# Squares, first value groups and bias products placed differently in a fused attention kernel

## The diff under test

- ScalarE squares all three later query quarters, each right behind its main part; VectorE squared the first of them before.
- The order of the first scores (s, by number of exponentials they feed) and value projections (v) was s1 v1 v2 s2 v3 s5; it is s1 v1 s3 v2 s4 v3 s6, and scores run further ahead in two more steps.
- The products of the table's tail are made in run 0, steps 4 to 11, 4 products a step, and copied out by VectorE at its end; those of the table's head are made in run 1, steps 4 to 11, in halves of 96 columns, 4 products a step.
- In the last bias step one wide product replaces four of the eight narrow ones.

```diff
-            pe.wait_ge(s_sqd, 1)
-            pe.wait_ge(s_sqa, 2)
+            pe.wait_ge(s_sqa, NQ - 1)
...
+BIAS_EARLY = range(4, 12)
...
-            def bias_product(j, bk):
+            def bias_tail(j, bk):
+
+                if j == 0:
+                    pe.wait_ge(s_vd, 3)
+                    pe.wait_ge(s_vback, 1)
+                    pe.wait_ge(s_tab, 48)
+                kind, first = divmod(j, 4)
+                for n in range(4 * first, 4 * first + 4):
+                    part = bk[32 * (n % 4):32 * (n % 4) + 32, :]
+                    if kind == 0:
+                        last = T_.matmul(part[:, TABLE_HEAD:2 * P], V[:, n, E - 32:E], table_tail[:, :, n], start=(n < 4), stop=(n >= C - 4))
+                    else:
+                        last = T_.matmul(part[:, 2 * P:2 * P + E], table_tail[:, 2 * P - 1 - TABLE_HEAD:2 * P - TABLE_HEAD, n].to_broadcast([P, 32]), V[:, n, :],
+                                         start=(n < 4), stop=(n >= C - 4))
...
+            def bias_head(j, bk):
...
+                half, first = divmod(j, 4)
+                at = slice(TABLE_HEAD // 2 * half, TABLE_HEAD // 2 * (half + 1))
+                for n in range(4 * first, 4 * first + 4):
+                    last = T_.matmul(bk[32 * (n % 4):32 * (n % 4) + 32, at], V[:, n, E - 32:E], table_head[:, at, n], start=(n < 4), stop=(n >= C - 4))
...
+                    rest = corr[:, 3:6, :].rearrange("p a d -> p (a d)").unsqueeze(1).to_broadcast([P, NQ, 3 * D0])
+                    T_.matmul(bk[:, 0:NQ * 3 * D0], flip[:, NQ, :], rest, start=True, stop=False)
                     for g in range(NQ):
-                        at = bk[:, 3 * D0 * g:3 * D0 * (g + 1)]
-                        T_.matmul(at, flip[:, g, :], corr[:, 0:3, :].rearrange("p a d -> p (a d)"), start=True, stop=False)
-                        last = T_.matmul(at, flip[:, NQ, :], corr[:, 3:6, :].rearrange("p a d -> p (a d)"), start=False, stop=True)
+                        last = T_.matmul(bk[:, 3 * D0 * g:3 * D0 * (g + 1)], flip[:, g, :], corr[:, 0:3, :].rearrange("p a d -> p (a d)"), start=False, stop=(g == NQ - 1))
...
-                scores_until(1)
-                if scores_first:
-                    values_of(1)
-                    values_of(2)
-                scores_until(2)
-                if scores_first:
-                    values_of(3)
-                scores_until(5)
+                for ahead, g in ((1, 1), (3, 2), (4, 3), (6, None)):
+                    scores_until(ahead)
+                    if scores_first and g:
+                        values_of(g)
...
-                        scores_until(2 * v + 2)
+                        scores_until({2: 8, 3: 9}.get(v, 2 * v + 2))
...
+                    if r == BIAS_RUN - 1 and step in BIAS_EARLY:
+                        bias_tail(BIAS_EARLY.index(step), CARRY_BANK(r))
                     if r == BIAS_RUN and step >= BIAS_FROM:
-                        bias_product(step - BIAS_FROM, CARRY_BANK(r))
+                        bias_head(step - BIAS_FROM, CARRY_BANK(r))
...
-                if n >= NQ + 2:
+                if n >= EARLY_PARTS:
                     act.wait_ge(s_main, n + 1)
                     A.activation(squares[:, n, :], later_q[:, BANK * (n - EARLY_PARTS):BANK * (n - EARLY_PARTS + 1)], ACT.Square).then_inc(s_sqa, 1)
...
-                if n == EARLY_PARTS:
-                    q1 = later_q[:, 0:BANK]
-                    v.tensor_tensor(squares[:, n, :], q1, q1, ALU.mult).then_inc(s_sqd, 1)
```

More of the change, by code:

```diff
@@ L42 @@
 BIAS_RUN, BIAS_FROM, BIAS_STEPS = 1, 4, (7, 9)
-BIAS_ROUNDS = tuple(((0, j),) for j in range(4)) + tuple(((kind, j), (kind, j + 1)) for kind in (1, 2) for j in (0, 2))
+BIAS_EARLY = range(4, 12)
 TABLE_HEAD = 192
@@ L339, in four_blocks @@
         s_main, s_warm = sem("main_part_ready"), sem("warm_operand_ready")
-        s_sqp, s_sqd, s_sqa = sem("squares_by_pool"), sem("squares_by_dve"), sem("squares_by_act")
+        s_sqp, s_sqa = sem("squares_by_pool"), sem("squares_by_act")
         s_vp = sem("values_projected")
@@ L564, in loop_loads @@
                     if i == FIRST_WEIGHTS:
-                        sp.wait_ge(s_bias, 1)
+                        sp.wait_ge(s_bias, 2)
                     if i == FIRST_WEIGHTS - 1:
@@ L799, in values @@
                     pe.wait_ge(s_va, 1)
-                if first and r in (BIAS_RUN + 1, BIAS_RUN + 2):
-                    pe.wait_ge(s_biast, 1 if r == BIAS_RUN + 1 else 3)
+                if first and BIAS_RUN <= r <= BIAS_RUN + 2:
+                    pe.wait_ge(s_biast, (1, 2, 4)[r - BIAS_RUN])
                 if first and r >= 2:
@@ L860, in turn_maxima @@
                 return last
-            def bias_product(j, bk):
+            def bias_tail(j, bk):
[11 more added lines that the diff above has]
+                                         start=(n < 4), stop=(n >= C - 4))
+                if j == 7:
+                    last.then_inc(s_bias, 1)
+            def bias_head(j, bk):
                 if j == 0:
                     pe.wait_ge(f_done, BIAS_RUN)
[L866 to L876, removed]
+                half, first = divmod(j, 4)
+                at = slice(TABLE_HEAD // 2 * half, TABLE_HEAD // 2 * (half + 1))
+                for n in range(4 * first, 4 * first + 4):
+                    last = T_.matmul(bk[32 * (n % 4):32 * (n % 4) + 32, at], V[:, n, E - 32:E], table_head[:, at, n], start=(n < 4), stop=(n >= C - 4))
                 if j == 7:
@@ L880, in bias_step @@
             def bias_step(n, bk):
-                pe.wait_ge(s_biast, n)
+                pe.wait_ge(s_biast, n + 1)
                 if n == 1:
@@ L1616, in base_but_last_head @@
                 if g == 0:
-                    dve.wait_ge(s_biast, 3)
+                    dve.wait_ge(s_biast, 4)
                     dve.wait_ge(s_w, WEIGHT_LOADS * 16)
@@ L1850, in take_bias @@
             def take_bias(n, bk):
-                dve.wait_ge(s_bias, n + 1)
-                if n == 0:
-                    v.tensor_copy(BT[:, :], bk[:, 0:2 * P + E]).then_inc(s_biast, 1)
+                dve.wait_ge(s_bias, n + 2)
+                if n < 0:
+                    v.tensor_copy(BT[:, TABLE_HEAD:], bk[:, TABLE_HEAD:2 * P + E]).then_inc(s_biast, 1)
+                elif n == 0:
+                    v.tensor_copy(BT[:, 0:TABLE_HEAD], bk[:, 0:TABLE_HEAD]).then_inc(s_biast, 1)
                 elif n == 1:
@@ L1973, in _ @@
                         dequantise()
+                    if r == BIAS_RUN - 1:
+                        take_bias(-1, CARRY_BANK(r))
                     if r == BIAS_RUN:
```

## The computation

```python
x = x + _layernorm(_L0_attn_ref(_layernorm(x), ...))    # in it:
attn = softmax(einsum('bhqd,bhkd->bhqk', q, k) * scale)
attn = attn + rel_table[clip(j - i + s - 1, 0, 2 * s - 2)]   # a bias of the distance
out = einsum('bhqk,bhkd->bhqd', attn, v)
...                                                     # three more blocks
```

## Where the time went without the edit

| | |
|---|---|
| median of 3 runs (lowest, highest) | 618.07 us (617.75, 618.68) |
| profiled execution: time, span of the slowest core | 618.07 us, 616.3 us |
| TensorE (PE) busy | 573.9 us, 93% |
| ScalarE (ACT) busy | 513.6 us, 83% |
| VectorE (DVE), GpSimd (POOL) busy | 415.9 us (67%), 41.5 us (7%) |
| all exponentials of the loop | x488, 452.1 us |
| idle of ScalarE before them, ended by scores | 10.5 us |
| product groups in run 1: 8 of 192 columns; 16 of 64; 16 of 128 | 0.67 to 0.71; 0.48; 0.44 us |
| granted TensorE clock | 0.998 to 1.000 on all cores |

### One profiled run, no edit

How to read it: one execution, slowest core, us unless ns; L and a number is a source line. 1 busy time by engine, 2 the same in 40 slices (tenths; PEclk the granted TensorE clock), 3 DMA queues, 4 the chain that set the end, 5 groups by cost and what they waited for, 6 DMA issues and landing times.

```text
span 616.3 us, 11834 instructions; the slowest of 8 cores (615.0 to 616.3 us)
## 1 busy us (share of the span) xinstructions
PE 573.9 (93%) x4539; PEld 178.9 (29%) x4543; DVE 415.9 (67%) x903; ACT 513.6 (83%) x599; POOL 41.5 (7%) x58
## 2 busy tenths in 40 slices
PE   1899999999999999999999999999999999988995
PEld 1432223222222122222212222221122244446463
DVE  5880266784648889854478984745889776569734
ACT  2779999999999999999999999999999953513243
POOL 5540100000100000001000000100000010010000
PEclk9999999999999999999999999999999999999999
DMA  8427345321112212112122121111121000000000
GB/s 233 124 75 147 98 125 167 98 65 59 58 50 68 64 55 63 54 54 61 52 55 63 54 61 56 53 52 61 54 63 57 2 2 1 2 0 2 0 4 11
DMA packets 29204, 37.31 MB, mean 61 GB/s; under 512 B 5494, under 2 KB 19062, under 8 KB 29014
## 3 DMA queue, kind: packets, MB, share of 16 engines
q1 hardware_dynamic: 28854, 36.23, 20.6%
q10 hardware_dynamic: 288, 0.26, 0.2%
HBM read 33.00 MB, written 3.47 MB: 59 GB/s over the span
## 4 chain that ended last, share of the span: by engine, by line
PE 53%; ACT 26%; issue 10%; DVE 9%; DMA 1%; POOL 1%; DVEq 0%
ACT ring L1356 24%; PE banks L788 22%; PE banks L763 12%; PE banks L629 3%; PE banks L825 2%; PE banks L853 1%; PE banks L950 1%; PE banks L957 1%; PE banks L951 1%; PE banks L650 1%; DMA ident<-in_ident 1%; DVE XF L2084 1%; PE banks L963 1%; DVE stats L1532 1%; PE banks L838 1%
## 5 line engine op out<-in xcount | busy, mean ns | idle before, releaser
L1356 ACT ACTIVATE ring<-banks 128x1024 f32<-128x1024 f32 x488 | 452.1, 1100 | 11.3 <-PE banks L763 10.5
L788 PE MATMUL banks<-ring,VAUG 128*32 128x512 f32 x1952 | 260.0, 605 | 0.2 <-issue 0.2
L763 PE MATMUL banks<-head_q,head_k 64*128 64x512 bf16 x688 | 113.0, 383 | 8.4 <-ACT ring L1356 5.6
L763 PEld LDWEIGHTS banks<-head_q,head_k 64*128 64x128 bf16 x688 | 27.1, 93 | 124.1 <-ACT ring L1356 98.4
L788 PEld LDWEIGHTS banks<-ring,VAUG 128*32 128x32 f32 x1952 | 38.5, 108 | 81.8 <-issue 68.4
L763 PE MATMUL banks<-head_k 64*128 64x512 bf16 x336 | 57.0, 383 | 3.7 <-ACT ring L1356 2.2
L1893 DVE COPY acc_sb<-banks 128x512 f32<-128x512 f32 x24 | 16.6, 690 | 39.9 <-PE banks L788 39.9
L1506 POOL TENSOR_TENSOR rstd<-spread,minus_half 128x4 f32<-128x4 f32 (+1 forms) x13 | 13.0, 1003 | 420.0 <-DVE spread L1562 309.7
L1375 ACT ACTIVATE ring<-banks 128x640 f32<-128x640 f32 x32 | 20.8, 701 | 20.7 <-PE banks L951 20.7
L1720 DVE TENSOR_REDUCE group_max<-banks 128x1 f32<-128x512 f32 x36 | 24.9, 691 | 16.1 <-PE banks L853 14.9
L763 PEld LDWEIGHTS banks<-head_k 64*128 64x128 bf16 x336 | 13.8, 93 | 59.5 <-ACT ring L1356 48.4
(11 more groups left out here) (329 smaller groups left out, 644.0 us busy)
## 6 DMA issues: line engine op xcount, KB each, us to landing
head_k<-k_parts SPq DMA_DIRECT2D x124, 96.0 KB
head_q<-q_parts SPq DMA_DIRECT2D x84, 48.0 KB
head_k<-k_parts SPq DMA_DIRECT2D x124, 32.0 KB
head_k<-q_parts SPq DMA_DIRECT2D x42, 48.0 KB
eT<-in_table SPq DMA_DIRECT2D x1, 1536.0 KB, 10.7
eT<-in_ew SPq DMA_DIRECT2D x4, 384.0 KB, 4.4
head_q<-q_low SPq DMA_DIRECT2D x84, 16.0 KB
X<-in_x SPq DMA_DIRECT2D x4, 256.0 KB, 6.7
```

The lines of the kernel that those rows point to most:

```text
L763: last = T_.matmul(banks[:, 2 * (m % 3) + y, :], safe_k[b][rows_of, first:first + P], safe_q[b][rows_of, :], start=True, stop=True)
L788: last = T_.matmul(banks[32 * j:32 * (j + 1), 6 + r % 2, part], VAUG[:, tile, h // RUN, first:first + 32], held[j // 2][:, BANK * (j % 2) ...
L1356: A.activation(ring[:, u % RING, 2 * BANK * x_:2 * BANK * (x_ + 1)].rearrange("p (a n) -> p a n", a=2), banks[:, 2 * (m % 3):2 * (m % 3) + ...
```

## On the chip

New time over old: 0.9953, so close to no change.

| | before | after |
|---|---|---|
| median (lowest, highest) of 5 runs | 618.50 us (617.75, 618.68) | 615.02 us (614.88, 616.20) |
| span of the cores of one profiled run | 615.0 to 616.3 us | 611.7 to 613.2 us |
| exponentials of the loop, busy | 452.1 us | 451.9 us |
| idle of ScalarE before them, ended by scores | 10.5 us | 8.1 us |
| TensorE busy | 573.9 us | 573.0 us |

The ratio after/before is 0.9953, 95% interval 0.9938 to 0.9967: 3.5 us faster.

What follows compares the result with a forecast made beforehand. From 33 to about 484 us the loop binds, with ScalarE's exponentials setting the pace where nothing else is in it. Gains 0.9 + 0.6 + 1.9 + 0.6 = 4.0 us gave 614.1 us, 80% range 612.6 to 616.3.

Steps and rivals of the forecast that it cites:

- The bias term in run 1: Bias products in the loop: 2.1 us over ScalarE's pace before, steps of 1.87 afterwards; a gain of 1.9 us.
- The squares: Path before the loop: VectorE's 1.64 us square goes, so the norm chain and first scores come about 0.9 us earlier.
- The wait named as next: Before the loop: once VectorE's square is gone, GpSimd's low part, ending at 27.67 us, is waited for.
- The rival: Before the loop: ScalarE's added square delays its first key copy, so first scores come no earlier; slower overall had 0.04.
- The order of the first scores: Early loop: alternating scores and value products closes most of ScalarE's gaps of 0.59 and 0.39; counted 0.6 us.
- under the pace: In run 0: steps carrying half of the short bias products (0.24 us) last 1.77 in all, below ScalarE's 1.84 per step.
- its way to end slower: Key copy holds first scores and tails starve ScalarE in run 0 before TensorE's lag is gone: 619.6 us; slower 0.04.
- The flip products: Three of eight flip products, 0.22 us from one to the next, leave a stretch where TensorE binds: 0.6 us.
- Nothing later gives it back: After the four gains: the 4.0 us sum is kept, as the loop's loads and later stages follow it.
- 16 short products: Loop before the change: four steps hold 16 short bias products of 0.48 us and last 2.01.

Runs made afterwards that it cites:

- run 0: Not a follow-up but a stretch of the loop, from first scores to first turned sum, 14 value groups: 28.76 us before, 28.58 after.
- run 2: Not a follow-up but a stretch of the loop, from second to third turned sum, 13 value groups: 25.78 us before, 25.04 after.

## Afterwards

### Why the prediction was right, and where its terms were off

The prediction was 614.1 us, in a range of 612.6 to 616.3, as a sum of four gains of 0.9, 0.6, 1.9 and 0.6 us. The kernel took 615.02 us; the side and the range hold. Of the 0.9 us between the two, 0.4 is the time before (618.50 in five runs, where the prediction had 618.07 in three); the sum of 4.0 stands against 3.5 us measured and 3.3 at the landmarks. Two terms were too large by 0.42 and 0.45 us, two too small by 0.08 and 0.13, so the total is nearer than its parts.

Words used here: a run is 12 steps of the loop (two exponentials each), and its time is taken from the products that turn one sum, which lie early in the next run, to those that turn the next; the pace of ScalarE is the 1.81 us in which it takes the two exponentials of a step when nothing holds it up (their starts are 0.904 apart); "tails" are the bias products of the table's last 64 entries and their partner set, "heads" those of its first 192.

- **Main cause: the bias products.** With them alone changed, run 1 took 22.35 us and run 2 25.04, just as in the kernel with the whole change, against 23.80 and 25.78 before: 2.18 of the 3.34 us that the landmarks show. In run 1 two things work together. With the heads put back whole and the tails left in run 0, run 1 took 23.32 us: making the heads as halves in eight steps is worth 0.98 us once the tails are gone, and moving the tails 0.47 with whole heads. A step costs ScalarE only what it goes over ScalarE's own 1.81 us. Four steps of 2.20 go over by 0.39 each, eight steps of 1.87 by 0.06 each, though TensorE does the same work. A step with a tail group of four products lasts 1.75 to 1.77 in run 0 and stays under the pace.
- **The bias term in run 1 was put at 1.9 us and measured 1.45; this is the largest mis-sizing.** The prediction counted 2.1 us over ScalarE's pace before, and took off only 0.2 for what the buffers hide and what stays after the change. The loss before was near: twelve steps at 1.81 are 21.70 us and run 1 took 23.80, so 2.10 was lost. The step that failed is what stays: the kernel after took 22.35 and still loses 0.65. Its eight steps of 1.87 are 0.06 over each, and the step that turns the sum, 2.12 us in both kernels, is 0.31 over. The pace had been read as 0.92 us an exponential, from 25.77 us for 28 of them, which holds the whole length of the last one; their starts are 0.904 apart, and by 0.92 a step of 1.87 looks half as costly as it is. What the buffers hid is an estimate from these numbers: before, the steps were over by 4 x 0.39 + 4 x 0.20 + 0.31 = 2.67, of which 2.10 was lost and 0.57 hidden; with the heads whole and the tails moved 0.25 of 1.87 was hidden, and after the whole change 0.14 of 0.79.
- **The squares, put at 0.9 us, measured 0.98 between the last projection and the first scores** (8.32 to 7.34, medians of eight cores). With them alone moved to ScalarE the span fell by 0.95 us. The wait named as next, GpSimd's low part, is the one that the trace names: TensorE's row choice has 0.62 us of idle ended by it. The rival, that ScalarE's key copy binds, is out: with the squares alone it ended at 28.73 us, and the first scores came at 30.52. ScalarE's squares were expected to end 0.7 us ahead of the low part; after the change they end 1.1 us ahead (25.89 and 26.99).
- **The order of the first scores, put at 0.6 us, measured 0.18.** The prediction saw that TensorE must make the same products, but not how much that takes: alone the order won 0.40 us. The third and fourth exponential had started 0.70 and 0.51 us late; with the order alone changed four others, up to the 12th, started late by 0.87 together, the 12th by 0.41. In the kernel with the whole change the 12th starts 0.64 late. The sum counted the tails as free in run 0, "under the pace", and seven of eight are. The first, in step 4, is not, as TensorE is still behind there: with the tails started in step 5 instead, the stretch went from 28.58 back to 28.36 us, which is one tail group of 0.23 us. That tails starve ScalarE before TensorE has worked off its early lag stood in the prediction as a part of its way to end slower; it happened, in this one step. With the old order all the tails together cost 0.01 to 0.02 us, as ScalarE's late starts, the third and fourth, lie before them.
- **The flip products (the narrow products of the last bias step), put at 0.6 us, measured 0.73** in run 2, with TensorE binding from 86.7 to 96.6 us as it did from 90.1 to 100.6 before. 1.90 us of products became 1.22, which is 0.68. The other 0.05 lies ahead of them: from the turned sum to the start of that stretch it was 4.92 us (85.20 to 90.12) and is 4.87 (81.85 to 86.72). Why is not shown.
- **"Nothing later gives it back" held:** seven of eight cores kept what they had at the third turned sum, to 0.02 us, until the 23rd, 382.4 us later; the eighth took 0.2 us longer there.
- **Two readings were off and change no term.** The loop does not end at about 484 us but with its last exponential at 493.5, and the "16 short products" of a step in run 1 are eight products, as every float32 product leaves two records.

The Trainium skill, page "Perfetto Trace Analysis", section "Optimization Strategy", says that a kernel can have several regimes with different most-contended engines, and that interleaving them may help. This case's trace agrees and adds the size: the tails, moved from steps of 2.01 us, where TensorE bound, to steps with 0.28 us to spare, won 0.47 us, and spreading the heads inside their own stretch 0.98.

### What to carry to other kernels

Where two engines are both nearly full, count a step's work against the pace of the other engine, step by step and not as a sum: small extras in every step are free up to the spare time, large ones in a few steps are lost but for a small part that the buffers hide (here 0.57 us of 2.67, 0.25 of 1.87 and 0.14 of 0.79, no fixed amount). Take the pace from the starts of the instructions, as records that overlap make it look slower. A gap closed at the start of a loop is worth only what the engine that made it can catch up on. Put extra work behind the last late start of the engine that sets the pace (here at 42.4 us): that is earlier than the point where the chain of waits changes over to it (51.4 us), and work between the two was free. A landmark that each kernel passes once per run (here the products that turn a sum) cuts a 0.5% difference into stretches that agree to a few hundredths of a microsecond, also where the whole time scatters by more.

### What the runs showed of the hardware

- The time of the bias products does not go by their columns alone. Four products of the table's head, whose elements lie 64 bytes apart, take 0.34 us at 96 columns and 0.67 to 0.70 at 192; four of the tail's, also 64 bytes apart, take 0.23 at 64 columns; four with V as the moving operand, which lies without gaps, take 0.22 at 128 columns, twice as many. Their weights differ as well (32 columns of V in the first two sorts, one column of the table repeated 32 times in the third), so that the gaps in the moving operand are the cause is a reading and not shown. In the chain of waits of the kernel after, each line is a group of four products:

```profile
47.11 0.23 PE banks L871 x7
...
48.88 0.22 PE banks L873 x8
...
63.22 0.34 PE banks L885 x8
```

  The Trainium skill, page "SBUF — State Buffer", section "Door 1: The DMA port swizzle (why `[64,N]` ≈ `[32,N]`)", has a rule that fits: SBUF has lines of 16 bytes, and each access that goes to a new line pays a penalty. These three rows agree in direction; no run here changed the layout alone.
- From the first scores on, the same stretch on different cores, and in kernels run at other times, came out equal to 0.1 us or better (22.33 to 22.37 us for run 1 in four kernels), while the first scores of a kernel began up to 1.2 us apart on its cores (31.40 to 32.57 us before, 30.35 to 31.19 after).
- Exponentials of 128 x 1,024 that wait for nothing start 0.904 us apart, while their records last 1.02 us and more, so a merged row of them is longer than its count times the pace.
